# Scale and shift in two wide vector instructions, and low-part products last, in a two-layer conditioned transformer

## Chip, cores and metric

One core of one Trainium2 chip. The metric is the device time of one execution in microseconds, the median of several runs. Engines: TensorE (PE; PEld is its weight load), VectorE (DVE), ScalarE (ACT), GpSimd (POOL), SyncE (SP).

## Reference

Two transformer layers on x (128 sequences, 64 positions, 288 channels), each steered by a vector cond (128 x 288), one row for each sequence. Cut to what matters (layer 0 also normalises q and k with gains g_q and g_k):

```
shift_msa, scale_msa, gate_msa, shift_mlp, scale_mlp, gate_mlp = split(silu(cond) @ W_ada + b_ada)
h = layernorm(x) * (1 + scale_msa) + shift_msa
qkv = h @ W_qkv + b_qkv                          # 16 heads of 18
o = softmax(q k^T / sqrt(18)) v
x = x + gate_msa * (o @ W_proj + b_proj)
h = layernorm(x) * (1 + scale_mlp) + shift_mlp
x = x + gate_mlp * (gelu(h @ W_fc1 + b_fc1) @ W_fc2 + b_fc2)   # 1152 hidden
```

## The kernel before, in words

The 8192 positions are T = 64 tiles of 128 positions, two sequences of 64 each (SEQS = 2, L = 64). x stays in SBUF for the whole run. Four stages follow one another, each a block with a barrier at its end: attention_tiles for layer 0, mlp_groups for layer 0, then both for layer 1. A prologue (modulation, attention_weights) computes scales and shifts ("adapt", [128, 3, 128]: channel in 3 chunks, the last of 32 channels, by sequence), gates and first weights.

**Number format.** Products are made in a format that rounds its operands (F32R), so operands are split: hi is the rounded copy (by ACT), lo is the rest (raw minus hi, by POOL for x, by DVE for o and the hidden layer). A product of 256 channels is hi x hi, hi x lo and lo x hi, for two chunks of 128 channels: six matmuls. The 32 remaining channels (256 to 287) with their low parts and the bias rows lie stacked in one operand of 98 rows (100 in attention 0): one matmul more, "rest". `three` (L127 to L138) issues the seven for qkv and for the output projection, rest first (L133), then for each chunk hi x hi (L135), hi x lo weights (L136), lo x hi (L137). `fc1` does the same in the MLP for 512 columns (L1313 rest, L1315, L1316 with x_lo, L1317). fc2 (L1326 to L1328) has three products for each tile of a group.

**The path of a tile.** ACT normalises (xn, L775 or L150), PE transposes it to channels (channels_up, L144 and L145, into tp), DVE scales and shifts it into xs, ACT splits it (x_hi, and the high part of the rest twice: L788 to L790, L1283 to L1285; semaphore xhi), POOL makes x_lo and the low part of the rest (L604, L607; L1157, L1160; semaphore xlo), PE multiplies. Scale and shift in `modulate` (L153 to L161) are six tensor_scalar of 64 columns, one for each chunk and sequence (L159), with scale and shift as scalars of the partition. Layer 0's attention has its shift folded into rows of the weights and only multiplies, with one tensor_tensor of 384 columns (L674).

**Order of the work.** Each engine has its own program, written by hand as a function emit(i) of the iteration, and waits on semaphores. `steps` unrolls the first and last iterations and makes a loop of those between (attention: iterations 8 to 59 of 64, four at a turn; MLP: from 4 on, two at a turn); in the loop, semaphore values and addresses come from a register. In attention an iteration is one tile, with stages of other tiles interleaved: in attention 1 DVE does update and statistics of tile i-6, scale and shift of i, o_lo and o_rest of i-5 (L706, L707, semaphore olo), o (L697, L700), largest and subtract of i-2 (L648, L653). PE does x_up of i, scores (L1004), weighted values (L966), scores, transposes of the probabilities (L989; these wait for olo, since they write into the bank that L706 and L707 read), project of i-5, transposes of q and k (L994), qkv of i. `qkv` and `project` wait for xhi and xlo, or ohi and olo, ahead of `three`.

In the MLP four tiles make a group of 512 columns (GROUP = 4), and an iteration i prepares group i, computes group g = i-1 and updates group i-2. It goes over m = 0 to 8 (MT = 9 blocks of 128 hidden units). For each m PE does fc1(m), fc2 of two m earlier (LAG = 2) and, at m = 0, 2, 4, 6 (PREP), the transposes of one tile of the next group. ACT does the activation (hid, L1298) of m and at PREP the split of that tile after its scale and shift. DVE splits hid (h_hi L1230, h_lo L1232), at m = 1 updates the last group (L1219 adds the bias and frees the output bank, L1222 multiplies by the gate), at PREP scales and shifts, in layer 0 makes statistics at odd m. POOL adds to x (L1172) and, in layer 0, makes the factors of the norm (L178, L180). Before a group's first fc1 PE waits for xhi and xlo of all four tiles. fc2 of m = 0 of a group waits for L1219, of the other m for h_lo. SP issues the loads of weights, rows and gates.

Of the kernel before, what the change touches and what calls it, by code (L numbers as in the profile page):

```python
# [28 lines left out]
P = 128  # L29
# [100 lines left out]
def three(pe, dst, cols, acts, weights, rest_rows):  # L130

    (a_hi, a_lo, a_rest), (w_hi, w_lo, w_rest) = acts, weights
    pe.matmul(dst, a_rest[0:rest_rows, :], w_rest[0:rest_rows, cols], start=True, stop=False)  # L133
    for c in range(2):
        pe.matmul(dst, a_hi[:, c, :], w_hi[:, c, cols], start=False, stop=False)  # L135
        pe.matmul(dst, a_hi[:, c, :], w_lo[:, c, cols], start=False, stop=False)  # L136
        last = pe.matmul(dst, a_lo[:, c, :], w_hi[:, c, cols], start=False, stop=(c == 1))  # L137
    return last  # L138
# [14 lines left out]
def modulate(dve, dst, src, scale, shift, t):  # L153

    for c in range(3):
        n = P if c < 2 else REST
        for b in range(SEQS):
            cols, seq = slice(b * L, (b + 1) * L), ds(SEQS * t + b, 1)
            last = dve.tensor_scalar(dst[0:n, c, cols], src[0:n, c * P + b * L:c * P + (b + 1) * L],  # L159
                                     scale[0:n, c, seq], shift[0:n, c, seq], ALU.mult, ALU.add)  # L160
    return last  # L161
# [22 lines left out]
def modulation(w, res, dram, k, block):  # L184
# [64 lines left out]
    def _(pe):  # L249
# [6 lines left out]
        pe.wait_ge(ones_done, 2)  # L256
# [24 lines left out]
    def _(dve):  # L281
        dve.memset(condT[REST:REST + 1, 2, :], 1.0).then_inc(ones_done, 1)

        dve.memset(res[f"adapt0{SCALE_MSA}"][:, 2, :], 0.0).then_inc(ones_done, 1)
# [22 lines left out]
    def _(pool):  # L307
        pool.memset(res["mhalf"][:, :], -0.5).then_inc(rs_done, 1)
# [181 lines left out]
def attention_tiles(nc, w, res, dram, l, aw, mw, sems, rows_out):  # L490
# [4 lines left out]
    with ExitStack() as ctx:  # L495
# [25 lines left out]
            "started", "zero", "init", "xn", "xT", "xs", "xhi", "xlo", "qkv", "sq", "ss", "vh", "rr", "qraw", "qks", "vals",  # L521
# [17 lines left out]
        with nc.Block() as block:  # L539
# [96 lines left out]
            def _(dve):  # L636
# [28 lines left out]
                def scaled_x(t):  # L665
# [3 lines left out]
                    if not normed:  # L669
                        modulate(dve, xs, tp[:, XT_BANK, :], scale, shift, t).then_inc(s["xs"], 1)  # L670
                        return
                    b = scale[:, :, ds(SEQS * t, SEQS)].unsqueeze(3).broadcast_to([P, 3, SEQS, L])
                    src = tp[:, XT_BANK, 0:3 * P].rearrange("p (c b q) -> p c b q", c=3, b=SEQS)
                    dve.tensor_tensor(xs[:, :, :].rearrange("p c (b q) -> p c b q", b=SEQS), src, b, ALU.mult).then_inc(s["xs"], 1)  # L674
# [243 lines left out]
            def _(pe):  # L918
# [9 lines left out]
                def qkv(t, v, n):  # L928

                    pe.wait_ge(s["xhi"], 2 * t + 2)  # L930
                    pe.wait_ge(s["xlo"], 2 * t + 2)
# [489 lines left out]
```

## Time and profile before

| what | us |
|---|---|
| median of 3 runs | 2386.03 (2386.03 to 2386.07) |
| the profiled execution | 2381.42 |
| span of the profiled execution | 2379.6 |
| PE busy | 2191.7 (92%) |
| PE weight load busy | 1954.2 (82%) |
| DVE busy | 1710.5 (72%) |
| ACT busy | 1330.6 (56%) |
| POOL busy | 923.1 (39%) |
| mean granted clock of PE | 0.970 of full |

The span runs from the first to the last instruction of one execution that the hardware profiler recorded. Busy times are sums over the execution's instructions. Matmuls are pipelined: each lasts longer than the step to the next, so the rate is read from starts.

### The profile page before, as it was taken

What the parts mean: (1) busy time and instruction counts of PE and PEld (TensorE: products, weight loads), DVE (VectorE), ACT (ScalarE), POOL (GpSimd) and SP (SyncE); (2) the same over time, 40 slices, a digit from 0 to 9 for tenths busy, and PEclk for the clock granted to TensorE, in tenths of its full rate; (3) what the DMA queues carried; (4) which work ended last, traced back from release to release, by engine and by line L of the source; (5) the groups of instructions that cost most, each with busy time, mean ns of one, the idle gap of its engine ahead of it and who ended that gap; (6) DMA issues with size and microseconds to landing.
All of it is one profiled execution on the core that took longest, in us unless ns stands there. A gap on an engine that the chain in (4) does not pass through costs nothing. (4 is left out here: it accounts for less than half of the span.)

```text
span 2379.6 us, 69938 instructions
## 1 busy us (share of the span) xinstructions
PE 2191.7 (92%) x23831; PEld 1954.2 (82%) x23831; DVE 1710.5 (72%) x4384; ACT 1330.6 (56%) x3122; POOL 923.1 (39%) x1949
## 2 busy tenths in 40 slices
PE   8699999999959999999968999999997799999998
PEld 5489999999848887888857898888896688888887
DVE  6378888888756777777775777777776566666665
ACT  1488888888743333333327777777786433333332
POOL 2267777777622333333331333333332222222221
PEclk9899999999969999999989999999998799999999
DMA  7000000000200000000100000000011011111101
GB/s 257 24 16 19 19 19 19 19 19 19 63 20 11 21 21 20 11 19 20 42 16 7 19 17 15 17 17 17 15 40 39 13 41 40 40 40 40 35 24 50
DMA packets 63845, 72.73 MB, mean 31 GB/s; under 512 B 6702, under 2 KB 62082, under 8 KB 63752
## 3 DMA queue, kind: packets, MB, share of 16 engines
q1 hardware_dynamic: 63176, 70.92, 10.6%
q8 instruction: 56, 0.92, 0.2%
q10 hardware_dynamic: 576, 0.59, 0.1%
q14 instruction: 37, 0.30, 0.0%
HBM read 60.57 MB, written 10.91 MB: 30 GB/s over the span
## 5 line engine op out<-in xcount | busy, mean ns | idle before, releaser
L1326 PE MATMUL mg_yp<-w_hi,mg_h_hi 128*128 128x288 f32 x1152 | 345.6, 300 | 34.6 <-DVE mg_upd L1219 23.6
L1283 ACT ACTIVATE mg_x_hi<-mg_xs 128x256 fp32r<-128x256 f32 x128 | 53.5, 418 | 563.4 <-DVE mg_xs L159 563.4
L1230 DVE CAST mg_h_hi<-mg_hid 128x512 fp32r<-128x512 f32 x288 | 136.6, 474 | 294.9 <-ACT mg_hid L1298 292.5
L1327 PE MATMUL mg_yp<-w_lo,mg_h_hi 128*128 128x288 f32 x1152 | 339.5, 295 | 0.0
L1328 PE MATMUL mg_yp<-w_hi,mg_h_lo 128*128 128x288 f32 x1152 | 338.4, 294 | 0.0
L1157 POOL TENSOR_TENSOR mg_x_lo<-mg_xs,mg_x_hi 128x256 fp32r<-128x256 f32 x128 | 94.2, 736 | 509.3 <-ACT mg_x_rest L1285 509.3
L1326 PEld LDWEIGHTS mg_yp<-w_hi,mg_h_hi 128*128 128x128 f32 x1152 | 216.1, 188 | 68.3 <-DVE mg_upd L1219 30.8
L1298 ACT ACTIVATE mg_hid<-mg_hp 128x512 f32<-128x512 f32 x288 | 163.1, 592 | 125.4 <-PE mg_hp L1317 123.9
L1315 PE MATMUL mg_hp<-mg_x_hi,w_hi 128*128 128x512 f32 x576 | 227.9, 396 | 0.0
L1316 PE MATMUL mg_hp<-mg_x_lo,w_hi 128*128 128x512 f32 x576 | 227.1, 394 | 0.0
L1317 PE MATMUL mg_hp<-mg_x_hi,w_lo 128*128 128x512 f32 x576 | 226.2, 393 | 0.0
L178 POOL TENSOR_TENSOR rs<-ve,mhalf 128x1 f32 (+1 forms) x192 | 138.0, 719 | 226.9 <-DVE ve L172 215.5
L1327 PEld LDWEIGHTS mg_yp<-w_lo,mg_h_hi 128*128 128x128 f32 x1152 | 216.4, 188 | 8.6
L1232 DVE TENSOR_TENSOR mg_h_lo<-mg_hid,mg_h_hi 128x512 fp32r<-128x512 f32 x288 | 215.0, 746 | 9.9
L1328 PEld LDWEIGHTS mg_yp<-w_hi,mg_h_lo 128*128 128x128 f32 x1152 | 217.0, 188 | 0.0
L159 DVE TENSOR_SCALAR mg_xs<-mg_tp,adapt 128x64 f32<-128x64 f32 (+1 forms) x768 | 203.4, 332 | 18.3 <-PE mg_tp L145 13.1
L604 POOL TENSOR_TENSOR at_x_lo<-at_xs,at_x_hi 128x256 fp32r<-128x256 f32 x128 | 93.3, 729 | 264.9 <-ACT at_x_rest L790 264.9
L135 PE MATMUL at_qp<-wqkv_hi,at_x_hi 128*128 128x432 f32 x512 | 187.0, 365 | 0.0
L136 PE MATMUL at_qp<-wqkv_lo,at_x_hi 128*128 128x432 f32 x512 | 185.8, 363 | 0.0
L137 PE MATMUL at_qp<-wqkv_hi,at_x_lo 128*128 128x432 f32 x512 | 185.3, 362 | 0.0
L1004 PE MATMUL at_sp<-at_kT,at_qT 18*64 18x64 f32 x8192 | 180.2, 225 | 1.7 <-issue 1.1
L1004 PEld LDWEIGHTS at_sp<-at_kT,at_qT 18*64 18x64 f32 x8192 | 144.6, 134 | 35.8 <-issue 28.7
(180 smaller groups left out, 5840.4 us busy)
## 6 DMA issues: line engine op xcount, KB each, us to landing
at_gate<-gate SPq DMA_DIRECT2D x256, 72.0 KB, 2.6
mg_gate<-gate SPq DMA_DIRECT2D x64, 288.0 KB, 4.2
x<-in_x SPq DMA_DIRECT2D x8, 1152.0 KB, 13.3
out_x<-x SPq DMA_DIRECT2D x16, 576.0 KB, 5.2
mod_wm<-in_mod_w SPq DMA_DIRECT2D x4, 864.0 KB
w_lo_raw<-in_fc_w SPq DMA_DIRECT2D x6, 432.0 KB, 3.9
w_lo_raw<-in_fc_w SPq DMA_DIRECT2D x4, 576.0 KB, 4.3
wqkv_rest<-qkv_rows SPq DMA_DIRECT2D x128, 6.8 KB
```

The costliest lines, as they stand in the source:

```text
L135: pe.matmul(dst, a_hi[:, c, :], w_hi[:, c, cols], start=False, stop=False)
L136: pe.matmul(dst, a_hi[:, c, :], w_lo[:, c, cols], start=False, stop=False)
L137: last = pe.matmul(dst, a_lo[:, c, :], w_hi[:, c, cols], start=False, stop=(c == 1))
L159: last = dve.tensor_scalar(dst[0:n, c, cols], src[0:n, c * P + b * L:c * P + (b + 1) * L], scale[0:n, c, seq], shift[0:n, c, seq], ALU.mul ...
L1004: mm = pe.matmul(sp_[cols, e, c:c + L], qT[r:r + HD, g, cols], kT[r:r + HD, g, cols], start=True, stop=True)
L1232: dve.tensor_tensor(h_lo[:, m % 3, :], hid[:, m % 3, :], h_hi[:, m % 3, :], ALU.subtract).then_inc(s["hlo"], 1)
L1315: pe.matmul(dst, w1_hi[:, c, cols], x_hi[u][:, c, :], start=False, stop=False)
L1316: pe.matmul(dst, w1_hi[:, c, cols], x_lo[u][:, c, :], start=False, stop=False)
L1317: last = pe.matmul(dst, w1_lo[:, c, cols], x_hi[u][:, c, :], start=False, stop=(c == 1))
L1326: pe.matmul(dst, h_hi[:, r, cols], w2_hi[:, m, :], start=(m == 0), stop=False)
L1327: pe.matmul(dst, h_hi[:, r, cols], w2_lo[:, m, :], start=False, stop=False)
L1328: last = pe.matmul(dst, h_lo[:, r, cols], w2_hi[:, m, :], start=False, stop=(m == MT - 1))
```

## The change

What it does: `modulate` becomes two tensor_tensor of 384 columns, a multiplication by the scale from PSUM into xs and an addition of the shift in place, with a wait of DVE on its own semaphore between; attention 0 now calls it too, without shift, and keeps its one instruction. `three` and fc1 issue hi x hi and hi x lo weights first, then the products with x_lo or o_lo, then the rest; the wait for the low parts (xlo, olo) moves between the two parts, in fc1 for m = 0 only. As whole chunks are read now, the unused channels of the third chunk are zeroed: seven memsets on POOL for the adapt tensors (one on DVE goes), one on DVE for tp in each MLP.

```diff
-def three(pe, dst, cols, acts, weights, rest_rows):
+def three(pe, dst, cols, acts, weights, rest_rows, low_done, low):
     (a_hi, a_lo, a_rest), (w_hi, w_lo, w_rest) = acts, weights
-    pe.matmul(dst, a_rest[0:rest_rows, :], w_rest[0:rest_rows, cols], start=True, stop=False)
     for c in range(2):
-        pe.matmul(dst, a_hi[:, c, :], w_hi[:, c, cols], start=False, stop=False)
+        pe.matmul(dst, a_hi[:, c, :], w_hi[:, c, cols], start=(c == 0), stop=False)
         pe.matmul(dst, a_hi[:, c, :], w_lo[:, c, cols], start=False, stop=False)
-        last = pe.matmul(dst, a_lo[:, c, :], w_hi[:, c, cols], start=False, stop=(c == 1))
-    return last
+    pe.wait_ge(low_done, low)
+    for c in range(2):
+        pe.matmul(dst, a_lo[:, c, :], w_hi[:, c, cols], start=False, stop=False)
+    return pe.matmul(dst, a_rest[0:rest_rows, :], w_rest[0:rest_rows, cols], start=False, stop=True)
...
-def modulate(dve, dst, src, scale, shift, t):
-    for c in range(3):
-        n = P if c < 2 else REST
-        for b in range(SEQS):
-            cols, seq = slice(b * L, (b + 1) * L), ds(SEQS * t + b, 1)
-            last = dve.tensor_scalar(dst[0:n, c, cols], src[0:n, c * P + b * L:c * P + (b + 1) * L],
-                                     scale[0:n, c, seq], shift[0:n, c, seq], ALU.mult, ALU.add)
-    return last
+def modulate(dve, dst, src, scale, shift, t, half, done):
+    def per_sequence(a):
+        return a.rearrange("p c (b q) -> p c b q", b=SEQS)
+    def rows(a):
+        return a[:, :, ds(SEQS * t, SEQS)].unsqueeze(3).broadcast_to([P, 3, SEQS, L])
+    dst, src = per_sequence(dst[:, :, :]), per_sequence(src[:, 0:3 * P].rearrange("p (c n) -> p c n", c=3))
+    if shift is None:
+        dve.tensor_tensor(dst, src, rows(scale), ALU.mult).then_inc(done, 1)
+        return
+    dve.tensor_tensor(dst, src, rows(scale), ALU.mult).then_inc(half, 1)
+    dve.wait_ge(half, t + 1)
+    dve.tensor_tensor(dst, dst, rows(shift), ALU.add).then_inc(done, 1)
...
     @block.gpsimd
     def _(pool):
+        for l in range(2):
+            for part in (SCALE_MSA, SHIFT_MSA, SCALE_MLP, SHIFT_MLP):
+                if (l, part) != (0, SHIFT_MSA):
+                    pool.memset(res[f"adapt{l}{part}"][:, 2, :], 0.0).then_inc(ones_done, 1)
...
                 def qkv(t, v, n):
                     pe.wait_ge(s["xhi"], 2 * t + 2)
-                    pe.wait_ge(s["xlo"], 2 * t + 2)
...
                 def project(t):
                     pe.wait_ge(s["ohi"], 2 * t + 2)
-                    pe.wait_ge(s["olo"], t + 1)
...
             def _(dve):
+                dve.memset(tp[:, 2 * P:3 * P], 0.0).then_inc(s["init"], 1)
...
                 def fc1(g, u, m):
-                    pe.matmul(dst, w1_rest[0:rest, cols], x_rest[u][0:rest, :], start=True, stop=False)
                     for c in range(2):
-                        pe.matmul(dst, w1_hi[:, c, cols], x_hi[u][:, c, :], start=False, stop=False)
+                        pe.matmul(dst, w1_hi[:, c, cols], x_hi[u][:, c, :], start=(c == 0), stop=False)
+                        pe.matmul(dst, w1_lo[:, c, cols], x_hi[u][:, c, :], start=False, stop=False)
+                    if m == 0:
+                        pe.wait_ge(s["xlo"], 2 * GROUP * (g + 1))
+                    for c in range(2):
                         pe.matmul(dst, w1_hi[:, c, cols], x_lo[u][:, c, :], start=False, stop=False)
-                        last = pe.matmul(dst, w1_lo[:, c, cols], x_hi[u][:, c, :], start=False, stop=(c == 1))
+                    last = pe.matmul(dst, w1_rest[0:rest, cols], x_rest[u][0:rest, :], start=False, stop=True)
...
                     if within(g, NG):
                         pe.wait_ge(s["xhi"], 2 * GROUP * (g + 1))
-                        pe.wait_ge(s["xlo"], 2 * GROUP * (g + 1))
```

## Rows read from the trace of the kernel before

**Rows 1.** Windows by stage; columns: stretch, its length, busy time (count) of each engine.
```profile
83.00:640.00 557.00, 542.24 (x8558) 498.14 (x8558) 456.56 (x1027) 473.59 (x1125) 385.42 (x1066) 0.98 0.08 22
...
690.00:1230.00 540.00, 496.94 (x2925) 438.02 (x2925) 387.39 (x1095) 180.06 (x408) 182.69 (x308) 0.99 0.08 19
...
1250.00:1800.00 550.00, 532.10 (x8514) 488.43 (x8518) 400.50 (x1084) 433.51 (x1048) 163.29 (x298) 1.00 0.07 20
...
1840.00:2345.00 505.00, 471.57 (x2784) 417.73 (x2785) 331.56 (x789) 174.83 (x402) 134.77 (x189) 0.97 0.13 35
```

**Rows 2.** Who waited for whom, PE, 800 to 1190 us: total, times, longest.
```profile
PE mg_hp L1313 <- POOL mg_x_rest L1160: 13.5, 11, 1.2
PE mg_yp L1326 <- DVE mg_upd L1219: 10.4, 12, 0.9
PE mg_yp L1326 <- DVE mg_h_lo L1232: 6.5, 12, 0.6
```

**Rows 3.** Timeline of PE in MLP 0: start, duration, engine, line, operation [idle before].
```profile
1028.40 0.30 PE L1328 MATMUL mg_yp<-w_hi,mg_h_lo 128*128 128x288 f32 x1
1029.87 0.50 PE L1313 MATMUL mg_hp<-mg_x_rest,w_rest 98*128 98x512 f32 x1 [1.16 <-POOL mg_x_rest L1160]
1030.20 0.40 PE L1315 MATMUL mg_hp<-mg_x_hi,w_hi 128*128 128x512 f32 x1
1030.43 0.40 PE L1316 MATMUL mg_hp<-mg_x_lo,w_hi 128*128 128x512 f32 x1
```

**Rows 4.** Timeline of DVE in the same stage, group from 996 us on.
```profile
1000.38 1.59 DVE L159 TENSOR_SCALAR mg_xs<-mg_tp,adapt 128x64 f32<-128x64 f32 x6 [0.19 <-issue]
1004.20 0.43 DVE L1230 CAST mg_h_hi<-mg_hid 128x512 fp32r<-128x512 f32 x1 [2.23 <-ACT mg_hid L1298]
...
1011.86 1.59 DVE L159 TENSOR_SCALAR mg_xs<-mg_tp,adapt 128x64 f32<-128x64 f32 x6
```

**Rows 5.** Who waited for whom, PE in MLP 1, 1895 to 2330 us.
```profile
PE mg_yp L1326 <- DVE mg_upd L1219: 11.8, 14, 0.9
PE mg_yp L1326 <- DVE mg_h_lo L1232: 3.6, 14, 0.3
```

**Rows 6.** Timeline of PE in attention 0 (404 us) and attention 1.
```profile
404.09 0.69 PE L1004 MATMUL at_sp<-at_kT,at_qT 18*64 18x64 f32 x32
404.72 0.66 PE L994 MATMUL at_tp<-ident,at_qks 128*128 128x128 f32 x4
...
1508.17 0.69 PE L1004 MATMUL at_sp<-at_kT,at_qT 18*64 18x64 f32 x32
1509.11 1.09 PE L989 MATMUL at_tp<-ident,at_pr 128*128 128x128 f32 x8 [0.24 <-DVE at_o_rest L707]
1509.95 0.38 PE L133 MATMUL at_op<-wo_rest,at_o_rest 98*128 98x288 f32 x1
```

**Rows 7.** Timeline of DVE in attention 0 (402 us) and attention 1.
```profile
402.70 0.56 DVE L674 TENSOR_TENSOR at_xs<-at_tp,adapt 128x384 f32<-128x384 f32 x1 [0.55 <-PE at_tp L145]
...
1514.40 0.17 DVE L169 BATCH_NORM_AGGREGATE at_mv<-at_bn 128x2 f32<-128x6 f32 x1
1514.72 0.15 DVE L171 TENSOR_SCALAR nm<-at_mv 128x1 f32 x1
```

**Rows 8.** L1222 by source (ns: shortest/median/longest), and POOL's timeline in MLP 1.
```profile
L1222 DVE TENSOR_TENSOR mg_upd<-mg_upd,mg_gate x128: 445/748/1071, 739.8 to 2372.7; 128x288 f32<-128x288 f32 x128
...
2125.96 3.76 POOL L1172 TENSOR_TENSOR x<-x,mg_upd 128x288 f32 x4 [3.08 <-DVE mg_upd L1222]
```

**Rows 9.** Timelines of ACT, POOL (MLP 0) and PE (start of MLP 1).
```profile
1027.92 0.31 ACT L1285 ACTIVATE mg_x_rest<-mg_xs 32x128 fp32r<-32x128 f32 x1
...
1029.12 0.51 POOL L1160 TENSOR_TENSOR mg_x_rest<-mg_xs,mg_x_rest 32x128 fp32r<-32x128 f32 x1
...
1863.56 0.77 PE L1313 MATMUL mg_hp<-mg_x_rest,w_rest 98*128 98x512 f32 x1 [4.13 <-POOL mg_x_rest L1160]
```

**Rows 10.** Who waited for whom, PE's weight load, 1270 to 1780 us.
```profile
PEld at_sp L1004 <- issue: 12.3, 58, 0.2
```

## Prediction before the run

> **What bounds the kernel now.** I read the windows by stage first. The program is four stages in a row: attention of layer 0, MLP of layer 0, attention of layer 1, MLP of layer 1 [rows 1]. TensorE is busy for 542 of 557 us in the first, 497 of 540 in the second, 532 of 550 in the third and 472 of 505 in the fourth. So it bounds all four, and only the time in which it waits can be won. The whole question is which waits the change reaches.
>
> Second, the waits of TensorE in the steady part of MLP 0 [rows 2]: per group of four tiles (about 34 us, 540 over 16 groups) it waits 1.2 us for POOL's x_rest (the last low part), 0.87 us for DVE's first upd and 0.54 us for one h_lo. The timeline shows what the first costs in full [rows 3]: from the last fc2 product at 1028.40 to the first of fc1 at 1029.87 are 1.47 us. A step of 512 columns is 0.23 us (1030.20 to 1030.43), so one of 288 columns is 0.13 by its length; and the step after the wait is 0.33. The loss is 1.34 + 0.10 = 1.44 us. By the same reading an in-group wait costs its idle time and some 0.2 us of restart.
>
> Third, DVE in the same group [rows 4]. The six-instruction scale and shift takes 1.59 us. The first of a group, at 1000.38, is followed by 2.23 us in which DVE waits for ScalarE's hid of m=1: ScalarE's order puts the split of this tile's xs ahead of that activation, so hid waits for xs, h_hi for hid, and the upd rows (which TensorE waits for) come behind h_lo. The second, at 1011.86, ends at 1013.45, and by the same order the hid of m=3, its h_lo and TensorE's second wait come behind it.
>
> MLP 1 has the two in-group waits (11.8 and 3.6 us in 14 groups) but none for x_rest [rows 5]. In the loop of attention 1 TensorE waits for DVE's o_rest before L989: from the second block of scores (L1004) to the next transposes are 0.94 us, in attention 0, where nothing is awaited, 0.63 [rows 6]. The loss is 0.31 us per tile. The row of L989 names DVE's o_rest (L707) as its releaser, and L706 and L707 stand directly behind the scale and shift in DVE's program.
>
> **The change, part by part.**
>
> *Scale and shift.* The first new instruction (tensor by tensor from PSUM, 384 columns) is already in attention 0: 0.56 us [rows 7]. The second has the same columns, but two inputs in SBUF. No row has this form, so I bound it: 0.45 us is the fastest 288-column product with two SBUF inputs, 1.07 us the slowest [rows 8]. Alone I take 0.56, like the 384 columns of rows 7. Between the two stands a wait of DVE on its own semaphore. Nothing else is lost by it than what DVE has queued behind (L706 or the next h_hi). In the loop such a wait with an address from the loop's register leaves 0.15 us between end and start (1514.57 to 1514.72) [rows 7]; as the loop's registers may be ready by then, the lower bound is 0. So 0.56 + 0.15 + 0.56 = 1.27 us in place of 1.59: 0.32 us saved per tile. In the unrolled iterations, where addresses are constants, I take a gap near the lower bound and 0.43.
>
> What it is worth:
> - Attention 1, 52 loop iterations (of 64): 0.32 saved against a wait of 0.31, so the wait goes, 52 x 0.30 = 15.6 us, and some 0.5 us in the unrolled iterations, whose waits are short. Late next there is TensorE itself, as in attention 0.
> - In-group waits of both MLPs, 15 groups each (the first group has none): the first wait shrinks by 0.32; at the second TensorE itself is 0.32 earlier and DVE's chain 0.64, so it too shrinks by 0.32: 30 x 0.64 = 19.2 us. DVE is without a gap from h_hi of m=1 to the second scale and shift, so the two savings add.
> - Attention 0 keeps its single instruction: 0.
>
> *Order of the products.* Their number stays. The 98-row product moves to the end and costs the same there: 0.
>
> In MLP 0 the wait before a group becomes one for x_hi, and x_lo is needed four products (4 x 0.23 = 0.92 us) later. ScalarE ends the x_hi and x_rest parts at 1028.23, POOL the low part at 1029.63 [rows 9], TensorE would be ready at 1028.53. With the four scale-and-shifts of a group the chain comes 1.28 us earlier (1028.35), TensorE 0.64 (1027.89, needing x_lo at 1028.8). The wait is gone: 12 groups of 1.44 and two early ones that I count half, 18.7 us.
>
> In the attention stages, x_lo and o_lo are ready long before in the steady loop: 0. It counts in the ramps. The first fc1 of each MLP waits 4.13 us with TensorE idle [rows 9]; four serial tiles save 0.43 each and the low part 1.40: 3.1 us, twice 6.1. The first tile of attention 0 gains 1.4 (TensorE runs there at the lower level of its clock, 1.2 GHz, and four products last as long as the low part), the first of attention 1 the same and 0.43, its next two 0.43 and four products of 432 columns at 0.20 each, by their length: 1.4 + 1.8 + 1.2 + 1.2 = 5.6 us. The last project of each attention stage gains four products of 288 columns, 0.53, together 1.1.
>
> Now the wait stands between products, and behind it are queued the low products and everything else of TensorE. That costs something if the sequencer cannot pass it while earlier products still run. Bounds: 0, because in the loop three waits stand before L133 at 1509.95 and eight transposes from 1509.11 take 0.84, no more than 0.105 each [rows 6]; 0.09, because L1004 regularly shows 0.2 us of "issue" where other steps take 0.11 [rows 10]. I take 0: the wait in question stands in the same kind of row as L133.
>
> *Memsets.* POOL gets seven (128x128), DVE one per MLP and loses one. TensorE's first weights come by DMA long after, and in the MLPs ScalarE's eight copies of initialisation cover DVE's. If that cover were gone, two short memsets would stand bare, well under 1 us. No DMA and no wait of SP moves.
>
> **Sum:** 18.7 + 19.2 + 16.1 + 6.1 + 5.6 + 1.1 = 66.8 us. The profiled execution took 2381.4 us, its span 2379.6; the median of runs is 2386.0, 0.2% above, so I take the sum as it is: 2386.0 - 66.8 = **2319 us**.
>
> **A rule against it.** A row first: L1222, the same 288 columns with two SBUF inputs, takes 0.45 or up to 1.07 us, and does the latter while POOL adds to x (from 2125.96 on) [rows 8].
> The Trainium skill (SBUF — State Buffer, section "SBUF: two separate sides") says that a VectorE instruction with two SBUF inputs and a GpSimd instruction reading SBUF exclude each other for a whole instruction; by that rule, which the trace agrees with, the new addition can be held and the old six, which read PSUM, could not.
> What it would give is the slower rival below.
>
> **Rivals.**
> - *The addition collides with POOL.* At every tile it takes 0.56 + 0.61 = 1.17 us, the scale and shift 1.88, 0.29 more than now. Attention 1 loses 64 x 0.29 = 18.6, the in-group waits 60 x 0.29 = 17.4, while the order of the products still gives some 8: 2386 + 28 = 2414 us. It turns slower once the addition takes over about 1.0 us. Against it: POOL's add ends at 2129.72, and DVE's scale and shift of that group begins only after it, since the same add delays the DVE rows in front; at all other tiles POOL waits for the split that follows.
> - *The waits between products cost TensorE.* 0.09 x 3 x 128 = 35 us back: 2354 us. For it the L1004 rows, against it L133.
> - *The in-group waits stay*, because something else than the scale and shift is last (hid itself, or transposes): 19.2 us less gain, 2338 us. Against it, DVE's gapless rows.
>
> **Chances:** forecast 0.72, waits between products 0.13, in-group waits stay 0.09, collision 0.04; 0.02 is left for several small losses that add up to no change. A measurement of this kernel tells about 0.2% (4.8 us) from no change. Faster 0.94, same 0.02, slower 0.04. Range: the lower end takes the gap between the two instructions at 0 to 0.04 (60 x 0.11 = 6.6 us or more, 2312) and leaves 10 us for the ramps, of which rows show little, 2302; the upper takes in two rivals, 2355.
>
> **What would show it.** Attention 1: no idle before L989, 0.63 us from the second block of scores to the next transposes. MLP 0: no wait of L1313, a group 2.1 us shorter; MLP 1: a group 0.64 shorter; the wait for upd at 0.55 us. DVE: two rows of 0.56 with at most 0.15 between. Attention 0 as long as before; if it is longer, the waits between products cost. A second row near 1.1 us would prove the collision. The prediction is wrong if the idle before L1326 keeps its 0.87 us, or if a new wait stands before the first low product.

## The result and the profile after

The changed kernel takes **2319.07 us** (median of 4 runs, 2317.27 to 2321.2), the kernel before, measured beside it, 2386.03 (4 runs, 2385.54 to 2386.07). The ratio is 0.972, 95% interval 0.970 to 0.974: 67.0 us less. The profiled execution after took 2317.27 us, its span is 2315.5; the execution before had 2379.6, so the two traces differ by 64.1 us.

First the busy times, from the first part of the page of the kernel after:

```profile
PE 2189.4 (95%) x23831; PEld 1956.4 (84%) x23831; DVE 1617.3 (70%) x3617; ACT 1326.9 (57%) x3122; POOL 926.9 (40%) x1956
```

DVE has 93 us less work (1710.5 before), which is 192 scale-and-shifts, each of 1.59 - 0.55 - 0.56 = 0.48 us less. The time fell by less than that, and TensorE has the same work as before (2191.7), only in a shorter span. So what was won is idle time of TensorE, and one has to see where.

I measured each stage from its first transposes of xn to those of the next, in the timelines of TensorE (MLP 1 to the last compute instruction). A group of four tiles is the distance of the first fc1 of group 15 from that of group 1, divided by 14; a tile is the mean step of the loop's iterations.

| | before | after | saved | forecast |
|---|---|---|---|---|
| start to the first transposes | 84.0 | 83.5 | 0.5 | 0 |
| attention 0 | 603.5 | 603.0 | 0.5 | 1.9 |
| MLP 0 | 557.5 | 527.3 | 30.2 | 31.3 |
| attention 1 | 605.4 | 586.3 | 19.1 | 20.9 |
| MLP 1 | 524.7 | 510.9 | 13.8 | 12.7 |
| MLP 0, 1: transposes to first fc1 | 13.1, 13.1 | 9.9, 9.9 | 3.2, 3.1 | 3.05 each |
| MLP 0, 1: a group | 33.42, 31.73 | 31.48, 31.02 | 1.94, 0.71 | 2.1, 0.64 |
| attention 0, 1: a tile | 8.60, 8.85 | 8.60, 8.57 | 0, 0.28 | 0, 0.30 |

The windows of the kernel after, by stage (stretch, its length, busy time of PE, PEld, DVE, ACT, POOL, granted clock), answer to [rows 1]:

```profile
82.50:639.50 557.00, 543.39 (x8558) 498.88 (x8558) 457.38 (x1026) 473.23 (x1125) 387.11 (x1066) 0.98 0.08 22
686.00:1213.00 527.00, 495.80 (x2928) 439.25 (x2928) 366.04 (x885) 181.59 (x412) 190.67 (x323) 0.98 0.09 21
1213.00:1765.00 552.00, 543.55 (x8683) 499.31 (x8683) 380.71 (x857) 444.56 (x1075) 168.74 (x308) 0.99 0.08 21
1800.00:2300.00 500.00, 487.82 (x2891) 434.11 (x2892) 308.03 (x534) 176.14 (x399) 135.17 (x188) 0.99 0.13 37
```

In attention 1 TensorE is now busy 98% of the stage (97% before), in MLP 0 94% (92%), in MLP 1 98% (93%). The transposes behind the second block of scores show it for one tile; they answer to [rows 6], where 0.94 us lay between the two starts and 0.24 of it was a wait for o_rest:

```profile
1450.07 0.69 PE L1008 MATMUL at_sp<-at_kT,at_qT 18*64 18x64 f32 x32
1450.69 1.09 PE L993 MATMUL at_tp<-ident,at_pr 128*128 128x128 f32 x8
```

0.62 us, as in attention 0, and nothing awaited.

On DVE, in the same stage, the first two rows are the new scale and shift; the third is o_lo, which with o_rest behind it used to be late:

```profile
1457.25 0.56 DVE L168 TENSOR_TENSOR at_xs<-at_tp,adapt 128x384 f32<-128x384 f32 x1 [0.85 <-PE at_tp L147]
1457.94 0.56 DVE L170 TENSOR_TENSOR at_xs<-at_xs,adapt 128x384 f32<-128x384 f32 x1
1458.41 0.42 DVE L712 TENSOR_TENSOR at_o_lo<-at_tp,at_o_hi 128x256 fp32r<-128x256 f32 x1
```

The multiplication runs from 1457.25 to 1457.81, then comes a gap of 0.13, then the addition until 1458.50. In the gap stands DVE's wait for its own predecessor, whose value comes from the loop's register; in the unrolled iterations the gap is 0.03 us, in all three stages. In the MLP the same pair by tile (ns: shortest, median, longest):

```profile
L168 DVE TENSOR_TENSOR mg_xs<-mg_tp,adapt x128: 542/550/558, 687.5 to 2267.4; 128x384 f32<-128x384 f32 x128
L170 DVE TENSOR_TENSOR mg_xs<-mg_xs,adapt x128: 557/558/611, 688.1 to 2268.1; 128x384 f32<-128x384 f32 x128
```

So 0.55 + 0.12 + 0.56 = 1.23 us in place of 1.59; the forecast had 1.27. The longest of 128 additions is 0.61. Beside 122 of them POOL does nothing; the other six, each in the first group of an MLP, overlap POOL's x_lo and x_rest.

At a group's start, where [rows 3] had 1.47 us between the last fc2 product and the first of fc1, the timeline of TensorE now reads:

```profile
976.75 0.30 PE L1336 MATMUL mg_yp<-w_hi,mg_h_lo 128*128 128x288 f32 x1
976.89 0.40 PE L1319 MATMUL mg_hp<-mg_x_hi,w_hi 128*128 128x512 f32 x1
977.12 0.40 PE L1320 MATMUL mg_hp<-mg_x_hi,w_lo 128*128 128x512 f32 x1
...
977.82 0.63 PE L1324 MATMUL mg_hp<-mg_x_lo,w_hi 128*128 128x512 f32 x2
978.28 0.39 PE L1325 MATMUL mg_hp<-mg_x_rest,w_rest 98*128 98x512 f32 x1
978.52 0.30 PE L1334 MATMUL mg_yp<-w_hi,mg_h_hi 128*128 128x288 f32 x1
```

0.14 us between the two, the step of one fc2 product, and the two products with x_lo follow without a pause: the wait for POOL is gone from both places. The waits of TensorE inside the groups are shorter but not gone. From 780 to 1160 us (MLP 0; the answer to [rows 2], of which the x_rest line has disappeared):

```profile
PE mg_yp L1334 <- DVE mg_upd L1224: 7.4, 12, 0.7
PE mg_yp L1334 <- DVE mg_h_lo L1237: 0.7, 3, 0.4
```

and from 1845 to 2265 us (MLP 1, the answer to [rows 5]):

```profile
PE mg_yp L1334 <- DVE mg_upd L1224: 5.6, 14, 0.4
```

### The profile page after: what moved, and what is told of

Same layout as the page of the kernel before. It is cut to its first block and busy times, and to the rows that moved or that the text cites. A ratio compares the mean times of both kernels' runs of the same rounds, so it can differ in the third digit from the quotient of the medians.

```text
span 2315.5 us, 68391 instructions
## 1 busy us (share of the span) xinstructions
PE 2189.4 (95%) x23831; PEld 1956.4 (84%) x23831; DVE 1617.3 (70%) x3617; ACT 1326.9 (57%) x3122; POOL 926.9 (40%) x1956
## 5 line engine op out<-in xcount | busy, mean ns | idle before, releaser
L1334 PE MATMUL mg_yp<-w_hi,mg_h_hi 128*128 128x288 f32 x1152 | 346.1, 300 | 15.4 <-DVE mg_upd L1224 13.4
L1319 PE MATMUL mg_hp<-mg_x_hi,w_hi 128*128 128x512 f32 x576 | 238.7, 414 | 4.5 <-ACT mg_x_rest L1290 4.5
L135 PE MATMUL at_qp<-wqkv_hi,at_x_hi 128*128 128x432 f32 x512 | 207.9, 406 | 12.7 <-ACT at_qk L818 8.0
L1324 PE MATMUL mg_hp<-mg_x_lo,w_hi 128*128 128x512 f32 x576 | 180.0, 394 | 0.0
L1176 POOL TENSOR_TENSOR x<-x,mg_upd 128x288 f32 (+1 forms) x128 | 117.4, 947 | 130.2 <-DVE mg_upd L1227 130.2
L855 ACT ACTIVATE at_prT<-at_tp 128x512 f32<-128x512 f32 x256 | 146.2, 597 | 34.6 <-PE at_tp L993 34.5
## 6 DMA issues: line engine op xcount, KB each, us to landing
x<-in_x SPq DMA_DIRECT2D x8, 1152.0 KB, 13.5
```

Of the source, the lines that this page charges most:

```text
L135: pe.matmul(dst, a_hi[:, c, :], w_hi[:, c, cols], start=(c == 0), stop=False)
L855: act.activation(prT[:, 4 * n:4 * n + 4, :], tp[:, PT_BANK[n], :].rearrange("p (g q) -> p g q", g=4), ACT.Copy)\
L1319: pe.matmul(dst, w1_hi[:, c, cols], x_hi[u][:, c, :], start=(c == 0), stop=False)
L1324: pe.matmul(dst, w1_hi[:, c, cols], x_lo[u][:, c, :], start=False, stop=False)
L1334: pe.matmul(dst, h_hi[:, r, cols], w2_hi[:, m, :], start=(m == 0), stop=False)
```

## The experiments

Ten kernels ran later in three batches, each batch on another chip and beside the kernel before. That one has a median of 2385.0 to 2385.2 us in all three, but its single executions spread from 2369.1 to 2396.6. So I read a step from the stages of each trace and use the medians as a check. As a yardstick the changed kernel ran once more, in the last batch.

One source of the spread lies ahead of all stages: in the traces of `more_waits` and `split_later_six` the first transposes start at 71.7 and 70.8 us, in all others at 82.3 to 84.1. No edit touches that part; why it differs is open.

**The changed kernel again.** No edit.

> The changed kernel itself on this chip, as the yardstick for rest_last_once and the other experiments: 2319 us, groups of 31.5 us in MLP 0 and 31.0 in MLP 1, 8.57 us per tile in attention 1.

Measured: 2317.85 us (2317.6 to 2322.07), ratio 0.973 (0.969 to 0.977). The groups are 31.50 and 31.03 us, the tile of attention 1 8.57, as in the first trace. Differences below are against this run, and the groups of the kernel before are those of its first trace.

**One half of the change at a time.** `wide_only` has the two wide instructions with the old order of products and both waits in front:

```diff
 def three(pe, dst, cols, acts, weights, rest_rows, low_done, low):
+    pe.wait_ge(low_done, low)
+    pe.matmul(dst, a_rest[0:rest_rows, :], w_rest[0:rest_rows, cols], start=True, stop=False)
     for c in range(2):
-        pe.matmul(dst, a_hi[:, c, :], w_hi[:, c, cols], start=(c == 0), stop=False)
+        pe.matmul(dst, a_hi[:, c, :], w_hi[:, c, cols], start=False, stop=False)
         pe.matmul(dst, a_hi[:, c, :], w_lo[:, c, cols], start=False, stop=False)
-    pe.wait_ge(low_done, low)
-    for c in range(2):
-        pe.matmul(dst, a_lo[:, c, :], w_hi[:, c, cols], start=False, stop=False)
-    return pe.matmul(dst, a_rest[0:rest_rows, :], w_rest[0:rest_rows, cols], start=False, stop=True)
+        last = pe.matmul(dst, a_lo[:, c, :], w_hi[:, c, cols], start=False, stop=(c == 1))
+    return last
...
+                        pe.wait_ge(s["xlo"], 2 * GROUP * (g + 1))
                     for m in range(MT):
```

> Only the scale and shift is changed (two instructions of 384 columns); products and waits stand as before. Theory (both parts count, and they overlap at the group starts of MLP 0): attention 1 gives 16 us, the in-group waits 19, the waits before a group of MLP 0 shrink by 0.64 each instead of going (8 us), the ramps 5: 2386 - 48 = 2338 us. Rival 'the wide instructions give all': 2319. Rival 'the order of the products gives most': above 2360.

`order_only` has the new order and waits with the old six instructions:

```diff
 def modulate(dve, dst, src, scale, shift, t, half, done):
...
-    dve.tensor_tensor(dst, src, rows(scale), ALU.mult).then_inc(half, 1)
-    dve.wait_ge(half, t + 1)
-    dve.tensor_tensor(dst, dst, rows(shift), ALU.add).then_inc(done, 1)
+    for c in range(3):
+        n = P if c < 2 else REST
+        for b in range(SEQS):
+            cols, seq = slice(b * L, (b + 1) * L), ds(SEQS * t + b, 1)
+            last = dve.tensor_scalar(dst[0:n, c, cols], src[0:n, c * P + b * L:c * P + (b + 1) * L],
+                                     scale[0:n, c, seq], shift[0:n, c, seq], ALU.mult, ALU.add)
+    last.then_inc(done, 1)
```

> Only the order of the products and the place of their wait is changed; the scale and shift are six instructions of 64 columns. Theory: attention 1 keeps its wait before the transposes (8.85 us per tile) and the MLPs keep 0.87 and 0.54 us in the group; the wait before a group of MLP 0 loses 0.95 of its 1.44 us (12.7 us), MLP starts give 2.8, attention ramps and ends up to 5.5: 2386 - 21 = 2365 us. Rival 'the wide instructions give all': 2386.

| | us (range) | ratio to before (95%) | group MLP 0 / 1 | tile attention 1 |
|---|---|---|---|---|
| before | 2385.1 | | 33.42 / 31.73 | 8.85 |
| wide_only | 2333.08 (2332.6 to 2338.3) | 0.978 (0.974 to 0.983) | 31.92 / 30.97 | 8.55 |
| order_only | 2368.67 (2361.3 to 2372.7) | 0.993 (0.991 to 0.995) | 32.85 / 31.76 | 8.86 |
| the change | 2317.85 (2317.6 to 2322.1) | 0.973 (0.969 to 0.977) | 31.50 / 31.03 | 8.57 |

Attention 1 is decided at once: its loop gains all of 0.3 us per tile by the wide instructions and nothing by the order. The two savings, 52.0 and 16.5 us, add up to 68.5, about the 67.3 of the whole.

The MLP is not as I had it. In `order_only` the wait at the group's start is gone, as it should be, and what was forecast as 1.44 us per group (0.95 expected of this kernel alone, whose DVE is not faster) came to 0.57. The waits of TensorE from 800 to 1150 us show where it went; in [rows 2] the upd line had 0.87 us at a time:

```profile
PE mg_yp L1332 <- DVE mg_upd L1222: 15.2, 11, 1.5
PE mg_yp L1332 <- DVE mg_h_lo L1235: 5.5, 11, 0.5
PE mg_hp L1322 <- POOL mg_x_rest L1162: 0.2, 1, 0.2
```

The next wait has grown to 15.2 / 11 = 1.38 us. TensorE starts its group earlier, and stands for longer a moment later. The timeline of DVE says why, here up to a group's first scale and shift (927.28) and then once round to that of the next group:

```profile
922.72 0.44 DVE L1233 CAST mg_h_hi<-mg_hid 128x512 fp32r<-128x512 f32 x1 [1.63 <-ACT mg_hid L1301]
923.20 0.83 DVE L1235 TENSOR_TENSOR mg_h_lo<-mg_hid,mg_h_hi 128x512 fp32r<-128x512 f32 x1
...
926.67 0.69 DVE L1235 TENSOR_TENSOR mg_h_lo<-mg_hid,mg_h_hi 128x512 fp32r<-128x512 f32 x1
927.28 1.59 DVE L166 TENSOR_SCALAR mg_xs<-mg_tp,adapt 128x64 f32<-128x64 f32 x6
931.10 0.43 DVE L1233 CAST mg_h_hi<-mg_hid 128x512 fp32r<-128x512 f32 x1 [2.23 <-ACT mg_hid L1301]
...
942.48 0.47 DVE L1233 CAST mg_h_hi<-mg_hid 128x512 fp32r<-128x512 f32 x1 [2.14 <-ACT mg_hid L1301]
...
949.09 0.44 DVE L1233 CAST mg_h_hi<-mg_hid 128x512 fp32r<-128x512 f32 x1 [1.63 <-ACT mg_hid L1301]
...
955.79 0.45 DVE L1233 CAST mg_h_hi<-mg_hid 128x512 fp32r<-128x512 f32 x1 [1.63 <-ACT mg_hid L1301]
...
960.36 1.59 DVE L166 TENSOR_SCALAR mg_xs<-mg_tp,adapt 128x64 f32<-128x64 f32 x6
```

From 922.72 on DVE waits for no other engine until the scale and shift of 927.28, the first of the next group, is done: h of m=7, statistics, h of m=8 and of m=0 lie end to end. So DVE starts it when its own queue lets it, not when TensorE has the transposes ready. Behind it come, by ScalarE's order, the split, hid of m=1, h and upd, for which TensorE waits. Now the wait's end is set by DVE and ScalarE alone, and an earlier TensorE only waits longer.

The round from 927.28 to 960.36 is 33.08 us, the length of a group, and DVE stands for another engine in it four times only: behind each scale and shift, 7.63 us in all, while ScalarE makes the split and then an activation whose input TensorE has long delivered. So this ring of DVE and ScalarE sets the length of a group in MLP 0, and each of the four scale-and-shifts lies on it. The traces bear that out: in the loop (mean of groups 6 to 13) these four waits add up to 7.62 or 7.63 us per group in the kernel before, in the changed one and in every experiment that leaves ScalarE's order alone, whatever else is edited.

In the kernel before, the ring had one more link. There TensorE's late start reaches DVE at a group's start, as idle time before h_hi of m=0 and before the first scale and shift, which starts at 1000.38 [rows 4]:

```profile
998.19 0.69 DVE L1232 TENSOR_TENSOR mg_h_lo<-mg_hid,mg_h_hi 128x512 fp32r<-128x512 f32 x1
999.04 0.43 DVE L1230 CAST mg_h_hi<-mg_hid 128x512 fp32r<-128x512 f32 x1 [0.16 <-ACT mg_hid L1298]
999.50 0.69 DVE L1232 TENSOR_TENSOR mg_h_lo<-mg_hid,mg_h_hi 128x512 fp32r<-128x512 f32 x1
```

From h_lo to the instruction behind it are 0.85 and 0.88 us here; where nothing is awaited it is 0.61, as from 926.67 to 927.28 above. The link costs 0.51 us per group, and that is what the new order wins. In the loop a group of MLP 0 takes 33.58 us before, 33.06 in `order_only`, 32.08 in `wide_only` and 31.56 with both: the order is worth 0.52 and the wide instructions 1.50, with or without the other.

**The two wide instructions made longer.** The multiplication is made twice, which leaves the output as it is:

```diff
     dve.tensor_tensor(dst, src, rows(scale), ALU.mult).then_inc(half, 1)
-    dve.wait_ge(half, t + 1)
+    dve.wait_ge(half, 2 * t + 1)
+    dve.tensor_tensor(dst, src, rows(scale), ALU.mult).then_inc(half, 1)
+    dve.wait_ge(half, 2 * t + 2)
     dve.tensor_tensor(dst, dst, rows(shift), ALU.add).then_inc(done, 1)
```

> The changed kernel with its multiplication made twice, each with its own wait: 0.67 us more of VectorE per tile in attention 1 and both MLPs. Theory (VectorE's scale and shift lies on the path at these places): attention 1 gets a wait of about 0.63 us per tile (38 us), the in-group waits grow by 0.67 each (38), the wait before a group of MLP 0 comes back with about 1.1 (15), ramps 7: 2319 + 98 = 2417 us. Rival 'the in-group waits hang on something else': 2379 or less. Rival 'VectorE is off the path': 2319 to 2325.

Measured: 2401.16 us (2400.55 to 2405.38), ratio to before 1.007 (1.004 to 1.010), 83 us more than the change. What the repetition adds to a scale and shift is 0.59 us, less than the 0.67 expected:

```profile
966.46 0.55 DVE L168 TENSOR_TENSOR mg_xs<-mg_tp,adapt 128x384 f32<-128x384 f32 x1
967.04 0.56 DVE L170 TENSOR_TENSOR mg_xs<-mg_tp,adapt 128x384 f32<-128x384 f32 x1
967.73 0.56 DVE L172 TENSOR_TENSOR mg_xs<-mg_xs,adapt 128x384 f32<-128x384 f32 x1
```

The wait before the second multiplication leaves 0.03 us, the one before the addition 0.13. So the scale and shift takes 1.82 us (median in the loop). By stage attention 1 has 31 us more (a tile 9.07, +0.50 for +0.59 us of DVE), MLP 0 35 us (a group +2.17), MLP 1 19 us (+1.17). The waits that the change removes or shortens are back and larger than before, from 800 to 1150 us and, in attention 1, from 1300 to 1750 us:

```profile
PE mg_yp L1336 <- DVE mg_upd L1226: 17.9, 11, 1.7
PE mg_yp L1336 <- DVE mg_h_lo L1239: 7.3, 10, 0.8
```

```profile
PE at_tp L995 <- DVE at_o_rest L715: 21.1, 49, 0.4
```

So the length of the scale and shift is what acts in all three stages. With `order_only`, three lengths are at hand under one order of products: 1.23, 1.59 and 1.82 us give groups of 31.50, 32.85 and 33.67 us in MLP 0 and 31.03, 31.76 and 32.20 in MLP 1. From the shortest to the longest that is 3.7 us per us of scale and shift in MLP 0 and 2.0 in MLP 1; in the loop of MLP 0 alone, where a group grows from 31.56 to 33.93, it is 4.0. In MLP 0 all four scale-and-shifts of a group count, as the ring has it; in MLP 1 it is about two, which fits the two that stand before TensorE's waits.

**The new order with the waits left in front.** The change with both waits back ahead of all products, in `three` and, as before the change, ahead of a group's first fc1 (there the wait in fc1 goes). So it is `wide_only` with the new order:

```diff
 def three(pe, dst, cols, acts, weights, rest_rows, low_done, low):
+    pe.wait_ge(low_done, low)
     for c in range(2):
...
-    pe.wait_ge(low_done, low)
     for c in range(2):
         pe.matmul(dst, a_lo[:, c, :], w_hi[:, c, cols], start=False, stop=False)
...
                         pe.wait_ge(s["xhi"], 2 * GROUP * (g + 1))
+                        pe.wait_ge(s["xlo"], 2 * GROUP * (g + 1))
```

> The changed kernel with the new order of products, but the wait for the low parts ahead of all of them as before. Theory: the order in itself gives and costs nothing, only the place of the wait counts, so the time is that of wide_only, 2338 us, within 2 us. Rival 'the 98-row product costs or saves by its place': 672 products, at 0.02 us each 13 us off wide_only.

Measured: 2336.32 us (2326.6 to 2341.3), ratio 0.978 (0.973 to 0.983), the same as `wide_only` within either's spread; groups 31.93 and 31.01, against 31.92 and 30.97. So the order of the products by itself brings nothing here, and what `wide_only` lacks is the place of the wait: 15 to 18 us. By stage, `wide_only` against the change, that is 8.2 us in MLP 0, 4.8 in attention 1, 2.4 in attention 0 and 1.8 in MLP 1. The figures of the attention stages hold differences of the clock too (last section).

**More waits between the products.** Does a wait that is already met cost TensorE something when it stands between two products? In `three` it is repeated twice, in each of 3 x 128 calls:

```diff
-    pe.wait_ge(low_done, low)
     for c in range(2):
+        pe.wait_ge(low_done, low)
         pe.matmul(dst, a_lo[:, c, :], w_hi[:, c, cols], start=False, stop=False)
+    pe.wait_ge(low_done, low)
     return pe.matmul(dst, a_rest[0:rest_rows, :], w_rest[0:rest_rows, cols], start=False, stop=True)
```

> The changed kernel with two more waits (already fulfilled) between the products of each of the 384 series for qkv and projection. Theory (TensorE's sequencer passes such waits while earlier products run): 2319 us, attention 0 at 8.60 and attention 1 at 8.57 us per tile. Rival 'a wait between products costs 0.09': 2 x 384 x 0.09 = 69 us more, 2388.

Measured: 2315.27 us (2310.4 to 2318.4), ratio 0.972 (0.966 to 0.977); tiles of 8.605 and 8.567 us against 8.601 and 8.567. By the tiles, 768 more such waits cost nothing that can be seen; the lower median says nothing, since the profiled execution had its short start (71.7 us). The rival that charged 0.09 us for each has fallen.

**POOL beside the addition.** The collision that the forecast gave 0.04 needs POOL at work when the addition starts. In both MLPs I let POOL add a scratch of 256 columns to itself as soon as the scale and shift is signalled by its first half, at the very moment of the addition; the output is the same:

```diff
                 def prepare(i, u, j):
                     n = GROUP * i + j
+                    pool.wait_ge(s["scaled"], n + 1)
+                    pool.tensor_tensor(beside[:, :], beside[:, :], beside[:, :], ALU.add)
                     pool.wait_ge(s["xhi"], 2 * n + 2)
```

> The changed kernel, and in both MLPs POOL adds 256 columns of a scratch tile (two inputs in SBUF) as soon as VectorE's multiplication is done, so beside VectorE's addition of the shift. The output is the same. Theory (such instructions exclude each other, as the rows of L1222 beside L1172 show): the addition grows from 0.56 to up to 1.2 us where POOL comes first, MLP 0 by 2.1 and MLP 1 by 1.1 us per group: up to 2319 + 48 = 2367 us; attention unchanged. Rival 'VectorE comes first, POOL waits': the addition stays at 0.56 and the time at 2319 to 2325.

Measured: 2346.44 us (2342.5 to 2349.6), ratio 0.984 (0.979 to 0.990), 29 us more than the change. The addition by source line, first in the MLPs, where POOL is beside it, then in attention 1, where it isn't:

```profile
L170 DVE TENSOR_TENSOR mg_xs<-mg_xs,adapt x128: 557/983/987, 686.4 to 2297.6; 128x384 f32<-128x384 f32 x128
L170 DVE TENSOR_TENSOR at_xs<-at_xs,adapt x64: 557/559/560, 1234.0 to 1766.5; 128x384 f32<-128x384 f32 x64
```

and one such meeting in the timelines of DVE and POOL:

```profile
1001.36 0.55 DVE L168 TENSOR_TENSOR mg_xs<-mg_tp,adapt 128x384 f32<-128x384 f32 x1
...
1001.99 0.61 POOL L1163 TENSOR_TENSOR mg_beside<-mg_beside 128x256 f32<-128x256 f32 x1 [0.50 <-DVE mg_xs L168]
1002.03 0.99 DVE L170 TENSOR_TENSOR mg_xs<-mg_xs,adapt 128x384 f32<-128x384 f32 x1
```

POOL starts 0.04 us ahead, and the addition, which reads both operands from SBUF, takes 0.43 us more; the multiplication is over before POOL starts and keeps its 0.55. In the loop of MLP 0 a group is 1.72 us longer than in the change, four times 0.43, as the ring has it. The addition ends at 1003.02, 0.42 us after POOL's 1002.60. That such an instruction and one of GpSimd that reads SBUF exclude each other for a whole instruction is what the Trainium skill says (SBUF — State Buffer, section "SBUF: two separate sides"); the trace agrees nearly: by the rule the addition would run from 1002.60 to 1003.16, and it is 0.14 us earlier. The collision is real, and in the change it doesn't occur in the loop, since POOL at that time waits for the split that comes behind the addition. With a POOL instruction of this length at every tile of the MLPs its price is 29 us, so this alone would not have made the change slower.

**ScalarE's split behind the next hid.** The cause of the waits inside the groups, as I had argued it, is ScalarE's order: the split of the tile's xs ahead of hid of the next m, so that hid waits for DVE. Here the splits of the first two tiles come one m later, behind that hid; the other two stay where they are:

```diff
         PREP = (0, 2, 4, 6)
+        SPLIT = (1, 3, 4, 6)
...
-                        if within(i, NG) and m in PREP:
-                            prepare(i, u, PREP.index(m))
+                        if within(i, NG) and m in SPLIT:
+                            prepare(i, u, SPLIT.index(m))
```

> The changed kernel; in the MLPs ScalarE makes the split of the first and second tile of a group at m=1 and m=3, behind the activation of that m, not at m=0 and m=2 ahead of the next activation. Theory (the scale and shift reaches TensorE through ScalarE's order, split ahead of hid, then VectorE's queue): both in-group waits go, MLP 0 from 31.6 to about 30.4, MLP 1 from 31.05 to 30.4 us per group: 2319 - 28 = 2291 us. Rival 'TensorE waits for VectorE's own amount of work': no gain, 2319.

Measured: 2289.69 us (2284.0 to 2290.0), ratio 0.960 (0.955 to 0.965), against 2291 expected. Both groups are 30.24 us, and from 800 to 1150 us no wait of TensorE is left. In the timeline of ScalarE hid is followed by the split, and waits for TensorE, not the other way round:

```profile
913.26 0.60 ACT L1304 ACTIVATE mg_hid<-mg_hp 128x512 f32<-128x512 f32 x1 [2.94 <-PE mg_hp L1326]
913.76 0.41 ACT L1289 ACTIVATE mg_x_hi<-mg_xs 128x256 fp32r<-128x256 f32 x1
```

In the windows of MLP 1 TensorE is busy without a break:

```profile
1800.00:2240.00 440.00, 440.00 (x2666) 400.43 (x2666) 286.61 (x493) 163.14 (x366) 127.98 (x174) 1.00 0.14 38
```

**The same in the kernel before.** With the same edit as its only one:

> The kernel before (six instructions, old order) with ScalarE's splits of the first two tiles later, as in split_later. Theory: in MLP 1 both in-group waits go without any change of the scale and shift (31.8 to 30.6 us per group), in MLP 0 they go too but the wait before a group stays or grows (33.6 to 32.3); attention unchanged: 2386 - 37 = 2349 us. Rival 'the length of the scale and shift itself is what counts': 2386.

Measured: 2304.23 us (2299.3 to 2313.6), ratio 0.968 (0.963 to 0.973). Of the 81 us, 69 are in the MLPs (46 and 23); another 13 in the profiled execution are its short start. Expected was 2349, because I held the wait at the group's start for POOL's matter. It vanished too: both groups are 30.11 us, with the six instructions and with the wait for x_rest in front of the group. So that wait, which [rows 2] names after POOL, was the same ring seen at another place: with DVE held up inside each group, the last tile's scale and shift came late, and POOL's low part behind it. In the MLPs this one reorder brings more than the whole change, which has 44 us there. What is left for the change is attention 1, where this kernel has its 8.85 us per tile (its stage 604.3 us, 586.2 in `split_later`), and the starts of the MLPs (13.2 and 13.4 us, against 10.4 and 10.2).

**The rest last only where it is waited for.** `split_later` has groups of 30.24 us, `split_later_six` 30.11. The forecast had priced the new place of the 98-row product at 0. This kernel is `split_later` with the new order in fc1 of m = 0 alone:

```diff
                 def fc1(g, u, m):
+                    if m:
+                        pe.matmul(dst, w1_rest[0:rest, cols], x_rest[u][0:rest, :], start=True, stop=False)
+                        for c in range(2):
+                            pe.matmul(dst, w1_hi[:, c, cols], x_hi[u][:, c, :], start=False, stop=False)
+                            pe.matmul(dst, w1_hi[:, c, cols], x_lo[u][:, c, :], start=False, stop=False)
+                            last = pe.matmul(dst, w1_lo[:, c, cols], x_hi[u][:, c, :], start=False, stop=(c == 1))
+                        last.then_inc(s["fc1"], 1)
+                        return
```

> split_later, but in the MLPs only the first series of a group (m=0) has the new order, the other eight have the 98-row product first as before. The groups of split_later take 30.24 us and those of split_later_six 30.11, both without any wait of TensorE. Theory (the place of the 98-row product costs some 0.015 us in each series of fc1): 30.12 us per group, 30 x 0.12 = 3.5 us less than split_later, 2286 us. Rival 'the 0.13 us come from something else than the order': 30.24 us per group, 2290.

Measured: 2286.26 us (2285.2 to 2287.1), ratio 0.959 (0.956 to 0.963), expected 2286. The group's length can be read from two starts; in `split_later`

```profile
907.81 0.40 PE L1320 MATMUL mg_hp<-mg_x_hi,w_hi 128*128 128x512 f32 x1
...
938.05 0.40 PE L1320 MATMUL mg_hp<-mg_x_hi,w_hi 128*128 128x512 f32 x1
```

30.24 us, and here

```profile
908.32 0.39 PE L1328 MATMUL mg_hp<-mg_x_hi,w_hi 128*128 128x512 f32 x1
...
938.43 0.39 PE L1328 MATMUL mg_hp<-mg_x_hi,w_hi 128*128 128x512 f32 x1
```

30.11. The new order for m = 1 to 8 costs 0.13 us per group, 0.13 x 32 = 4 us in all. It moves the 98-row product and the two with x_lo alike, and which of them costs was not separated. This is the fastest of the kernels, 99 us below the one before and 31.6 below the change.

## Why the prediction was right, and where it was not

The sum was 66.8 us and the median moved by 67.0. By its steps:

- **Scale and shift, 1.27 in place of 1.59.** Measured 1.23, and 1.15 in the unrolled iterations. The addition takes the 0.56 that was estimated without a row of its form. The collision did not occur in the loop, for the reason given: POOL waits at that time.
- **Attention 1, 16.1 us for the wait before the transposes.** Right in place and nearly in size: 52 x 0.283 = 14.7 us in the loop where 15.6 was forecast, all of it by the wide instructions (`wide_only`).
- **MLP 1, 9.6 us inside the groups.** 14 groups became 0.71 shorter each where 0.64 was forecast, and `order_only` and `scale_twice` show that it comes from the length of the scale and shift. Right.
- **Starts of the MLPs, 3.05 us each.** Measured 3.2 and 3.1. `wide_only` has 1.5 and 1.3 of them, where four scale-and-shifts of 0.43 would be 1.7; `order_only` has 1.0 and 1.4, where 1.4 was forecast. The halves add up to less than the whole; the rest was not traced.
- **MLP 0, 18.7 us at the start of the groups and 9.6 inside. This is the step that failed**, though its sum held: 14 groups became 27.2 us shorter (33.42 to 31.48), and 2.1 us per group, the forecast's figure, would be 29. In the changed kernel the waits even look as forecast: the one at the start is gone, the first in-group wait is 0.62 us (7.4 / 12) where 0.55 was expected, and the second has nearly vanished. What was wrong is to price each wait by itself and add: 1.44 us per group for the wait at the start and 0.64 for the other two. The runs show no such parts. The order alone wins 0.57 per group, where 0.95 was expected of it, since the next wait grows from 0.87 to 1.38. The wide instructions alone win 1.50, where 0.64 at the start and 0.64 inside were expected, since all four of them lie on the ring and not two. And the reorder in `split_later_six`, which touches neither POOL's work nor the wait for it, removes the start's wait with the rest. That the sum came out is in part luck: one half was 0.38 too high and the other 0.22 too low, and what sets the group, four scale-and-shifts of 0.36 us and the 0.52 of the order, happens to be near 1.44 + 0.64.
- **The new place of the 98-row product, 0.** The new order costs 0.13 us per group, some 0.015 per series, where TensorE has no other wait (`rest_last_once`), up to 4 us. It didn't show, because TensorE still waits in the groups of the change, and works it off there.
- **Ramps and ends of the attention stages, 6.7 us: mis-sized in attention 0.** The first tile's qkv in attention 0 does start 1.45 us less late (its wait 3.06 before, 1.61 after; 1.4 forecast), but the stage as a whole gained only 0.5. TensorE spent more of the ramp at 1.2 GHz. In the windows of 84 to 114 us, 10 us each, the granted clock was 0.50, 0.82 and 0.83 before; after, the rows (columns as above) are

```profile
84.00:94.00 10.00, 5.47 (x19) 4.29 (x17) 2.14 (x5) 4.39 (x13) 2.31 (x4) 0.67 0.01 1
94.00:104.00 10.00, 6.82 (x25) 5.87 (x25) 2.34 (x5) 4.46 (x12) 4.58 (x17) 0.67 0.02 5
104.00:114.00 10.00, 8.18 (x89) 7.01 (x89) 3.99 (x7) 4.84 (x12) 4.04 (x15) 0.68 0.05 16
```

and 1.00 from 114 on in both. A mean of 0.50 is all of the stretch at 1.2 GHz, one of 0.67 two thirds of it. Of the 30 us that makes 17 at the lower level before (10 + 3.6 + 3.4) and 19.6 after: 2.6 us more at half speed are 1.3 us of work, nearly what was won. Whether that belongs to the change stays open (below). In attention 1 the first tiles' qkv wait less (4.14 to 2.21, 1.75 to 0.66, 1.59 to 0.35 us), 4.3 us in all where 4.2 was forecast; the stage saved 19.1 where 20.9 was forecast, and half of the difference is the loop's. The end of attention 0 was not tried by itself.

The rivals: the collision has the price of `pool_beside`, with an addition of 0.98 us and not 1.17, and doesn't occur in the loop; waits between products cost nothing that can be seen (`more_waits`); and the in-group waits did shrink, which the last rival denied.

## What to carry to other kernels

When several waits of the bounding engine hang on the same helper engine, don't add their lengths: follow the helper's queue once round and see for whom it stands still. What lies on such a ring counts at its full length and as often as it occurs, and a wait taken away elsewhere reappears at the next place. Before making the late instruction shorter, look whether something that doesn't need it is queued behind it: here, moving ScalarE's split behind the activation won more in the MLPs than the faster scale and shift, and both together are the fastest kernel.

## What the runs showed of the hardware

- **The ramp of the clock differs between executions of one kernel.** In `changed_again` the same windows begin with

```profile
84.00:94.00 10.00, 6.12 (x20) 4.83 (x20) 2.14 (x5) 3.73 (x11) 1.60 (x3) 0.66 0.01 1
94.00:104.00 10.00, 6.90 (x25) 5.89 (x25) 2.34 (x5) 4.36 (x13) 4.56 (x16) 0.66 0.02 5
```

and go on with 0.66, 0.66 and 0.83 until 134 us: some 31 us at the lower level. Attention 0 took 607.7 us where the first trace of this kernel had 603.0, at the same 8.60 us per tile. Over all kernels that stage took 601 to 610 us. This is more than what the change does there, so gains in this ramp can't be read from one trace.

- **A wait of DVE for its own previous instruction** leaves 0.03 us between the two in the unrolled iterations, and before the addition 0.12 to 0.13 us in the loops. In `scale_twice` the same kind of wait before the repeated multiplication leaves 0.03 us in the loops too. So the wait alone is not what the 0.12 us are for; what is was not tested.
- **Beside an instruction of GpSimd** that reads SBUF and starts 0.04 us earlier, an addition of DVE with both inputs in SBUF takes 0.98 us in place of 0.56 (`pool_beside`).
- **The name behind a wait is the last link only.** The 13.5 us that [rows 2] put down to POOL went away with an edit that touches neither POOL nor its data.
